# A two-layer LoRA kernel on eight cores: first transfers in another order, A_down transposes inside the second layer, and half of the residual added into w0

## The chip, the cores and the metric

The kernel runs on the 8 cores of one Trainium2 chip. Every core does the same work on its own 8 sequences of 32 tokens (256 tokens), and no core waits for another. The metric is the device time of the slowest core in microseconds; the time of a kernel is the median of its runs.

## The reference, cut to what matters

```python
# layer 0, per token x (512), one adapter per sequence, rank 16
x = x + (x @ base_weight.T + base_bias + (x @ A0[id0].T) @ B0[id0].T)
# layer 1, F = 1376, rank 16, another adapter per sequence
gate = x @ W_gate.T + 0.5 * (x @ A_gate[id1].T) @ B_gate[id1].T
up   = x @ W_up.T   + 0.5 * (x @ A_up[id1].T)   @ B_up[id1].T
act  = silu(gate) * up
x = x + act @ W_down.T + 0.5 * (act @ A_down[id1].T) @ B_down[id1].T
```

All of it is float32. The inputs are 64 sequences of 32 tokens; the adapters are picked per sequence from 32 (layer 0) and 16 (layer 1).

## The kernel before, in words

**Layout.** Activations stand transposed: 128 features on the partitions, 4 blocks k of them, 256 tokens in the free dimension. A float32 product is made of three matmuls of the fp32r type: each operand is split into a high part (ACT casts it, `wgu_split`, `w0_split` and so on) and the rest (DVE subtracts the high part, `wgu_rest` and so on), and PE adds lo x hi, hi x lo and hi x hi into PSUM. F is padded to 11 tiles j of 128.

**Layer 0.** `w0_tiles(k)` and `w0_rows(k, m)` add base_weight x into the four `out_bank`s, one per block m of outputs. The residual is added on PE by an identity matrix: 4 times `ident` x x_lo and `ident` x x_hi (lines 665 to 667 of the kernel before). The low rank part needs the gathered rows of A0, which PE transposes (`a0T_bank`), a rank product into `rank_bank`, a mask per sequence, and `b_rows`. ACT and DVE then read `out_bank` plus bias into `x1_parts`, high part and rest ("x_parts" below).

**Layer 1.** For each j: gate and up weights (`gu_weights(j, s)`; for j = 0 lines 702 to 707), 12 matmuls each; the low rank part (`gu_ranks(j)`, 6 matmuls); silu on ACT, the product `h_raw` on DVE, its split; the down projection (`down_rows`) and its rank product (`down_ranks`). Three gu_banks take turns, so j = 3 overwrites the bank of j = 0 and waits for h_raw of j = 0 (line 573). Below, g0, u0, g1 and so on are the gate and up weights of tile j, d0 the down weights.

**The gathered rows of A_gate, A_up and A_down** come through GpSimd's indirect DMAs and are turned by PE: `agu_transposes` (8 tiles) and `ad_transposes` (11 tiles, in lots of 4, 4 and 3). Before, the A_down lots use the three gu_banks, and stand in layer 0: the first two ahead of `b_rows(0)`, the third behind `b_rows(3)`. ACT and DVE copy them out as high part and rest (`ad_split`, `ad_rest`), in five pieces.

**What sets the order.** Each engine's program is written out by hand and runs in order; semaphores join them. DMAs go through three queues: SP's (x rows and ids, w0, mask, then all gate, up and down tiles in the order g0 u0 g1 u1 d0 g2 u2 d1 g3 u3 ...), ACT's (x in three cuts, const), and GpSimd's (gathers of a0, A_gate/A_up, b0, A_down, then the first and the rest of the B rows). The memsets `issued(n)` count the gathers issued, and SP waits on that count at four places so that the loads do not run ahead of the gathers. Before the rest of the B rows GpSimd waits for gate tile 1 (line 236).

Of the kernel before, what the change touches and what calls it, by code (L numbers as in the profile page):

```python
# [24 lines left out]
P = 128  # L25
# [20 lines left out]
FOLDED = J - 2  # L46


def lora_ffn_program(nc, t, outT):
    ctx = ExitStack()  # L50
    with ctx:  # L51
# [31 lines left out]
        tick = sb("tick", [P, 6])  # L83
# [35 lines left out]
        adT_bank = gu_bank  # L119
# [42 lines left out]
        w0_hi_ready, w0_lo_ready, w0_used = sem("w0_hi_ready"), sem("w0_lo_ready"), sem("w0_used")  # L162
        a0T_done, a0T_hi_ready, a0T_lo_ready = sem("a0T_done"), sem("a0T_hi_ready"), sem("a0T_lo_ready")
# [22 lines left out]
        @block.sync  # L186
        def _(sp):

            def load_w0(k):
                sp.dma_start(w0_raw[:, k, :], t["w0"][k - 1]).then_inc(w0_in[k], 16)  # L190

            sp.dma_start(rows_sb[:], t["rows"]).then_inc(rows_in, 16)
            sp.dma_start(w0_raw[:, 0, HALVES[0]], t["w0_first"][0]).then_inc(w0_first_in[0], 16)
            sp.dma_start(w0_raw[:, 0, HALVES[1]], t["w0_first"][1]).then_inc(w0_first_in[1], 16)
            load_w0(1)
            sp.wait_ge(gathered, 1)
            load_w0(2)
            load_w0(3)
            sp.dma_start(mask_sb, t["mask"]).then_inc(mask_in, 16)

            pieces = [(j, s, arrived[j]) for j in range(J) for s, arrived in enumerate((gate_in, up_in, wd_in))]
            pieces.sort(key=lambda piece: piece[0] + 2 * (piece[1] == 2))
            for n, (j, s, arrived) in enumerate(pieces):
                if n in (0, 2, 4, 7):
                    sp.wait_ge(gathered, {0: 2, 2: 4, 4: 5, 7: 6}[n])
                sp.dma_start(ffn_raw[:, j, s], t["ffn"][j, s]).then_inc(arrived, 16)  # L206
            for tiles in OUT_CUTS:
                for m in range(*tiles):
                    sp.wait_ge((out_even_ready, out_odd_ready)[m % 2], m // 2 + 1)
                sp.dma_start(outT[:, slice(*tiles), :], out_sb[:, slice(*tiles), :]).then_inc(out_done, 16)  # L210
            sp.wait_ge(out_done, 16 * len(OUT_CUTS))

        @block.gpsimd
        def _(pool):
            def gather(dst, arrived, table, rows):

                nc.gpsimd.indirect_dma_start(dst, None, table, bass.IndirectOffsetOnAxis(rows.bitcast(U32), 0)  # L217
                                             ).then_inc(arrived, 16)

            def issued(n):  # L220
                nc.gpsimd.memset(tick[:, n:n + 1], 0.0).then_inc(gathered, 1)  # L221

            ids0, ids1 = rows_sb[:, 0, 0:1], rows_sb[:, 0, 1:2]
            cut = BGU_FIRST * 2 * P
            pool.wait_ge(row_ready, 1)
            gather(a0_raw[:], a0_in, t["a0"], ids0)
            issued(0)
            gather(a_raw[:, 0:2 * H], agu_in, t["a_gu"], ids1)
            issued(1)
            gather(b0_raw[:], b0_in, t["b0"], ids0)  # L230
            issued(2)
            gather(a_raw[:, 2 * H:], ad_in, t["a_d"], ids1)
            issued(3)
            gather(b_raw[:, 0:cut], b_in[0], t["b_first"], ids1)
            issued(4)
            pool.wait_ge(gate_in[1], 16)
            gather(b_raw[:, cut:], b_in[1], t["b_rest"], ids1)
            issued(5)

        @block.scalar  # L240
        def _(act):
            for i, cut in enumerate(X_CUTS):
                act.dma_start(x_raw[:, slice(*cut)], t[f"x{i}"]).then_inc(x_in[i], 16)
            act.dma_start(const_sb[:], t["const"]).then_inc(const_in, 16)
            act.wait_ge(zeroed, 1)
            nc.scalar.activation(silu_sb[0][:, 0:1], zeros[:], ACT.Silu)

            def w0_split(k):
                act.wait_ge(w0_in[k], 16)
                nc.scalar.copy(w0_tile(k)[0], w0_raw[:, k, :]).then_inc(w0_hi_ready, 1)  # L250
# [52 lines left out]
            for half, own in enumerate(HALVES):  # L303
                act.wait_ge(w0_first_in[half], 16)
                nc.scalar.copy(w0_tile(0)[0][:, own], w0_raw[:, 0, own]).then_inc(w0_hi_ready, 1)  # L305
                x_split(half)
            w0_split(1)
            x_split(2)
# [5 lines left out]
            w0_split(3)  # L314
            act.wait_ge(b0_in, 16)
            nc.scalar.copy(bw_hi[:], b0_raw[:]).then_inc(bw_hi_ready, 1)
            t_split(1)
# [3 lines left out]
            ad_split(0)  # L321
# [7 lines left out]
            ad_split(1)  # L329
            ad_split(2)  # L330
            wgu_split(1, 0)
            wgu_split(1, 1)
            ad_split(3)
            ad_split(4)
            bgu_split(0)
            wgu_split(2, 0)
            act.wait_ge(rankgu_done, 1)
            parts = rank_bank[:].rearrange("p (q part n) -> p q part n", q=NQ, part=2)
            nc.scalar.copy(ranklo_sb[:], parts[:, :, 1]).then_inc(ranklo_ready, 1)
            wgu_split(2, 1)  # L340
            bgu_split(1)
            for s in range(2):
                act.wait_ge(tgu_raw_ready, s + 1)
                nc.scalar.copy(tgu_hi[:, s], tgu_raw[:, s]).then_inc(tgu_hi_ready, 1)
            bgu_split(2)
            wd_split(0)
# [34 lines left out]
        def _(dve):  # L381
# [4 lines left out]
            def w0_rest(k):  # L386
                dve.wait_ge(w0_hi_ready, k + 2)
                hi, lo = w0_tile(k)
                rest(lo, w0_raw[:, k, :], hi).then_inc(w0_lo_ready, 1)

# [51 lines left out]
            for half, own in enumerate(HALVES):  # L442
# [3 lines left out]
                x_rest(half)  # L446
            w0_rest(1)
            x_rest(2)
            w0_rest(2)
            dve.wait_ge(a0T_hi_ready, 1)  # L450
# [3 lines left out]
            dve.wait_ge(bw_hi_ready, 1)  # L454
            rest(bw_lo[:], b0_raw[:], bw_hi[:]).then_inc(bw_lo_ready, 1)
# [3 lines left out]
            t_rest(1)  # L459
            agu_rest(0)  # L460
            agu_rest(1)
            wgu_rest(0, 0)
            ad_rest(0)
# [8 lines left out]
            ad_rest(1)  # L472
            ad_rest(2)
            wgu_rest(1, 0)
            wgu_rest(1, 1)
            ad_rest(3)
            ad_rest(4)
            bgu_rest(0)
            wgu_rest(2, 0)
            dve.wait_ge(ranklo_ready, 1)  # L480
            parts = rank_bank[:].rearrange("p (q part n) -> p q part n", q=NQ, part=2)
            nc.vector.tensor_tensor(ranksum_sb[:], parts[:, :, 0], ranklo_sb[:], ALU.add).then_inc(ranksum_ready, 1)
            dve.wait_ge(ranksum_ready, 1)
# [9 lines left out]
            wgu_rest(2, 1)  # L493
# [4 lines left out]
            bgu_rest(2)  # L498
            wgu_rest(3, 0)
# [45 lines left out]
        def _(pe):  # L545
# [119 lines left out]
            for m in range(KT):  # L665
                mm(out_tile(m), ident[:], x_lo[:, m])
                mm(out_tile(m), ident[:], x_hi[:, m])
# [16 lines left out]
            pe.wait_ge(ad_in, 16)  # L684
            ad_transposes(0, 4)
            pe.wait_ge(agu_lo_ready, 1)
            ad_transposes(4, 8)
# [8 lines left out]
            pe.wait_ge(agu_lo_ready, 2)  # L696
            ad_transposes(8, J)


            pe.wait_ge(ad_lo_ready, 1)  # L700
# [7 lines left out]
            pe.wait_ge(ad_lo_ready, 3)  # L708
# [9 lines left out]
            last.then_inc(rankgu_done, 1)  # L718
            gu_weights(1, 1)
            pe.wait_ge(ad_lo_ready, 5)  # L720
            gu_weights(2, 0)
            gu_weights(2, 1)
            pe.wait_ge(tgu_lo_ready, 2)
# [89 lines left out]
```

## Time and profile before

| what | value |
|---|---|
| median of 3 runs (lowest to highest) | 91.17 us (91.11 to 91.39) |
| the profiled execution, its own time | 90.28 us |
| its span on the slowest core (core 1); all cores | 88.7 us; 87.9 to 88.7 us |
| PE busy, span | 77.5 us, 87% |
| DVE, ACT, GpSimd busy | 51.8, 44.6, 6.7 us |
| DMA | 14.54 MB, mean 164 GB/s over the span |
| chain that ended last | PE 56%, DMA 28%, GpSimd 5% |

The profile is of one execution, read on the slowest core unless another is named; the time of that execution is the span plus what lies around it. Times in the views are from the span's start. A timeline row gives the start, the duration, the engine, the line and the operation with its tile; in brackets stands the idle time of the engine before it and what ended it. Matmuls overlap, so the distance of two starts tells more than a duration. A line can be that of a helper: all matmuls have line 547, all high parts of gate and up tiles line 258.

### The profile page before, as it was taken

The page shows a single profiled execution, that of the slowest core. Times are in us where ns is not written, and L with a number is a line of the kernel's source. Part 1 is how long each engine was busy: PE and PEld are TensorE (multiplying, and loading weights), DVE is VectorE, ACT ScalarE, POOL GpSimd, SP SyncE. Part 2 cuts the span into 40 slices and gives each one's busy share as a digit, 9 for nine tenths or more (in the row PEclk, how much of TensorE's full clock was granted, in tenths as well). Part 3 has the DMA queues.
Part 4 walks back from the last instruction along what each step waited for, and adds up shares of the span by engine and source line. Part 5 has one row for each costly group of instructions (what it writes and reads, how often), then busy time and mean ns, then how long its engine had stood idle before and what let it go on. Part 6 is the DMA issues. An engine that isn't in the chain of part 4 may idle for free.

```text
span 88.7 us, 1974 instructions; the slowest of 8 cores (87.9 to 88.7 us)
## 1 busy us (share of the span) xinstructions
PE 77.5 (87%) x619; PEld 76.3 (86%) x619; DVE 51.8 (58%) x109; ACT 44.6 (50%) x101; POOL 6.7 (8%) x16
## 2 busy tenths in 40 slices
PE   0007999959999999799999999999999999999970
PEld 0006899959999999699999999999999999999960
DVE  2022555476995395899999919868292421625330
ACT  0633624387890575768977728274470503433140
POOL 0098600000400000000000000000000000000000
DMA  0779999999529789999999920000000000000014
GB/s 1 159 203 285 218 336 288 296 303 369 211 74 337 201 269 302 362 305 315 296 349 343 368 107 4 0 0 7 0 4 0 0 0 0 0 7 0 0 68 168
DMA packets 7513, 14.54 MB, mean 164 GB/s; under 512 B 976, under 2 KB 2000, under 8 KB 7376
## 3 DMA queue, kind: packets, MB, share of 16 engines
q1 hardware_dynamic: 6192, 10.36, 36.7%
q0 software_dynamic: 736, 3.47, 12.5%
q10 hardware_dynamic: 576, 0.59, 2.9%
q8 instruction: 5, 0.08, 0.4%
q14 instruction: 4, 0.03, 0.1%
HBM read 13.90 MB, written 0.52 MB: 163 GB/s over the span
## 4 chain that ended last, share of the span: by engine, by line
PE 56%; DMA 28%; POOL 5%; issue 4%; POOLq 1%; DVE 1%; ACT 1%; SPq 0%; DVEq 0%; ACTq 0%
PE gu_bank L547 34%; DMA ffn_raw<-ffn_dram 25%; PE out_bank L547 20%; POOL a_raw L217 3%; DMA rows_sb<-rows_dram 3%; PE rank_bank L547 2%; POOLq L51 1%; POOL b_raw L217 1%; ACT wgu_hi L258 1%; POOL tick L221 1%; DVE x_raw L541 1%; DVE h_raw L417 0%; ACT silu_sb L285 0%; SPq L206 0%; DVE rows_sb L433 0%
## 5 line engine op out<-in xcount | busy, mean ns | idle before, releaser
L547 PE MATMUL gu_bank<-x_parts,wgu_hi 128*128 128x256 f32 x176 | 25.3, 284 | 0.5 <-DVE h_raw L417 0.5
L547 PEld LDWEIGHTS gu_bank<-x_parts,wgu_hi 128*128 128x128 f32 x176 | 23.0, 192 | 0.7 <-issue 0.7
L547 PE MATMUL out_bank<-h_parts,wd_hi 128*128 128x256 f32 x88 | 16.4, 283 | 0.0
L384 DVE TENSOR_TENSOR wgu_lo<-ffn_raw,wgu_hi 128x512 fp32r<-128x512 f32 x22 | 15.1, 689 | 2.0 <-ACT wgu_hi L258 1.3
L547 PE MATMUL gu_bank<-x_parts,wgu_lo 128*128 128x256 f32 x88 | 15.2, 284 | 0.0
L258 ACT CAST wgu_hi<-ffn_raw 128x512 fp32r<-128x512 f32 x22 | 13.6, 622 | 1.2 <-DMA ffn_raw<-ffn_dram 1.1
L547 PEld LDWEIGHTS out_bank<-h_parts,wd_hi 128*128 128x128 f32 x88 | 13.7, 192 | 0.0
L547 PEld LDWEIGHTS gu_bank<-x_parts,wgu_lo 128*128 128x128 f32 x88 | 12.6, 192 | 0.0
L547 PE MATMUL out_bank<-h_parts,wd_lo 128*128 128x256 f32 x44 | 12.5, 283 | 0.0
L417 DVE TENSOR_TENSOR h_raw<-gu_bank,silu_sb 128x256 f32<-128x256 f32 x11 | 4.6, 422 | 11.6 <-ACT silu_sb L285 11.6
L285 ACT ACTIVATE silu_sb<-gu_bank 128x256 f32<-128x256 f32 x11 | 4.2, 381 | 13.7 <-PE gu_bank L547 13.7
L547 PE MATMUL out_bank<-x_hi,wgu_hi 128*128 128x256 f32 x16 | 4.5, 374 | 7.0 <-ACT x_hi L301 6.5
L547 PEld LDWEIGHTS out_bank<-x_hi,wgu_hi 128*128 128x128 f32 x16 | 3.2, 254 | 7.5 <-issue 7.5
L547 PEld LDWEIGHTS out_bank<-h_parts,wd_lo 128*128 128x128 f32 x44 | 8.4, 192 | 0.0
L384 DVE TENSOR_TENSOR wd_lo<-ffn_raw,wd_hi 128x512 fp32r<-128x512 f32 x11 | 7.5, 686 | 0.8 <-ACT wd_hi L270 0.8
L291 ACT CAST h_parts<-h_raw 128x256 fp32r<-128x256 f32 x11 | 4.5, 408 | 5.3 <-DVE h_raw L417 5.3
L270 ACT CAST wd_hi<-ffn_raw 128x512 fp32r<-128x512 f32 x11 | 6.8, 618 | 0.4 <-PE out_bank L547 0.3
L384 DVE TENSOR_TENSOR wgu_lo<-w_raw,wgu_hi 128x512 fp32r<-128x512 f32 (+1 forms) x5 | 2.9, 583 | 6.0 <-ACT wgu_hi L305 4.2
L547 PE MATMUL gu_bank<-tgu_hi,bgu_lo 128*128 128x256 f32 x22 | 6.2, 283 | 0.0
L547 PE MATMUL gu_bank<-tgu_lo,bgu_hi 128*128 128x256 f32 x22 | 6.2, 283 | 0.0
L547 PE MATMUL gu_bank<-tgu_hi,bgu_hi 128*128 128x256 f32 x22 | 6.2, 283 | 0.0
L384 DVE TENSOR_TENSOR h_parts<-h_raw,h_parts 128x256 fp32r<-128x256 f32 x11 | 4.7, 425 | 1.6 <-ACT h_parts L291 1.6
(105 smaller groups left out, 117.4 us busy)
## 6 DMA issues: line engine op xcount, KB each, us to landing
ffn_raw<-ffn_dram SPq DMA_DIRECT2D x33, 256.0 KB, 10.5
w_raw<-w_dram SPq DMA_DIRECT2D x3, 256.0 KB, 7.1
x_raw<-x_dram ACTq DMA_DIRECT2D x2, 128.0 KB, 3.4
w_raw<-w_first_dram SPq DMA_DIRECT2D x2, 128.0 KB, 5.0
x_raw<-x_dram ACTq DMA_DIRECT2D x1, 256.0 KB, 6.2
out_dram<-x_raw SPq DMA_DIRECT2D x1, 256.0 KB, 2.3
out_dram<-x_raw SPq DMA_DIRECT2D x2, 128.0 KB, 1.8
mask_sb<-mask_dram SPq DMA_DIRECT2D x1, 128.0 KB, 8.3
```

The lines of the kernel that those rows point to most:

```text
L51: with ctx:
L217: nc.gpsimd.indirect_dma_start(dst, None, table, bass.IndirectOffsetOnAxis(rows.bitcast(U32), 0)).then_inc(arrived, 16)
L221: nc.gpsimd.memset(tick[:, n:n + 1], 0.0).then_inc(gathered, 1)
L258: nc.scalar.copy(wgu_hi[j % WRING][:, s], ffn_raw[:, j, s]).then_inc(wgu_hi_ready, 1)
L270: nc.scalar.copy(wd_hi[j % RING][:], ffn_raw[:, j, 2]).then_inc(wd_hi_ready, 1)
L285: nc.scalar.activation(silu_sb[j % RING][:], gu_tile(j, 0), ACT.Silu).then_inc(silu_ready, 1)
L291: nc.scalar.copy(h_parts[j % RING][:, 0], h_raw[j % RING][:]).then_inc(h_hi_ready, 1)
L384: return nc.vector.tensor_tensor(lo, raw, f32(hi), ALU.subtract)
L417: nc.vector.tensor_tensor(h_raw[j % RING][:], gu_tile(j, 1), silu_sb[j % RING][:], ALU.mult).then_inc(h_raw_ready, 1)
L541: nc.vector.tensor_scalar(out_sb[:, m, :], out_tile(m), bias_sb[:, m:m + 1], None, ALU.add).then_inc(out_odd_ready, 1)
L547: return nc.tensor.matmul(out, w, v, start=start, stop=stop, skip_group_check=True)
```

## The change

Three things change together.

1. **First transfers.** x moves from ACT's queue to SP's, except its second cut; the first half of w0[0] moves to ACT's; const moves to SP's. GpSimd gathers b0 second and A_gate/A_up third. SP's waits on the gathers become 3, 4 and 5 instead of 2, 4, 5 and 6, and the last gather waits for gate tile 0 instead of 1.
2. **A_down.** Its transposes leave layer 0. The lots stand behind the weights of j = 0, behind the rank matmuls of layer 1, and behind the weights of j = 2; they use gu_bank 2 twice and then rank_bank. ACT's and DVE's copies move with them.
3. **Residual.** For k = 2 and 3, DVE adds the identity into the diagonal 128x128 square of w0[k] before it is split, and PE drops 4 of its 8 identity matmuls. ACT's split of those tiles waits for DVE.

Also, t is split ahead of b0 on ACT and DVE.

```diff
-        adT_bank = gu_bank
+        adT_bank = [gu_bank[2], gu_bank[2], rank_bank]
...
             sp.dma_start(rows_sb[:], t["rows"]).then_inc(rows_in, 16)
-            sp.dma_start(w0_raw[:, 0, HALVES[0]], t["w0_first"][0]).then_inc(w0_first_in[0], 16)
+            load_x(0)
             sp.dma_start(w0_raw[:, 0, HALVES[1]], t["w0_first"][1]).then_inc(w0_first_in[1], 16)
             load_w0(1)
+            load_x(2)
+            sp.dma_start(const_sb[:], t["const"]).then_inc(const_in, 16)
             sp.wait_ge(gathered, 1)
...
-                if n in (0, 2, 4, 7):
-                    sp.wait_ge(gathered, {0: 2, 2: 4, 4: 5, 7: 6}[n])
+                if n in (0, 2, 4):
+                    sp.wait_ge(gathered, {0: 3, 2: 4, 4: 5}[n])
...
+            gather(b0_raw[:], b0_in, t["b0"], ids0)
+            issued(1)
             gather(a_raw[:, 0:2 * H], agu_in, t["a_gu"], ids1)
-            issued(1)
-            gather(b0_raw[:], b0_in, t["b0"], ids0)
             issued(2)
...
-            pool.wait_ge(gate_in[1], 16)
+            pool.wait_ge(gate_in[0], 16)
             gather(b_raw[:, cut:], b_in[1], t["b_rest"], ids1)
-            issued(5)
...
-            for i, cut in enumerate(X_CUTS):
-                act.dma_start(x_raw[:, slice(*cut)], t[f"x{i}"]).then_inc(x_in[i], 16)
-            act.dma_start(const_sb[:], t["const"]).then_inc(const_in, 16)
+            act.dma_start(w0_raw[:, 0, HALVES[0]], t["w0_first"][0]).then_inc(w0_first_in[0], 16)
             act.wait_ge(zeroed, 1)
             nc.scalar.activation(silu_sb[0][:, 0:1], zeros[:], ACT.Silu)
+            act.dma_start(x_raw[:, slice(*X_CUTS[1])], t["x1"]).then_inc(x_in[1], 16)
...
+                if k >= FIRST_FOLDED:
+                    act.wait_ge(w0_folded, k - FIRST_FOLDED + 1)
                 nc.scalar.copy(w0_tile(k)[0], w0_raw[:, k, :]).then_inc(w0_hi_ready, 1)
...
             wgu_split(0, 0)
-            ad_split(0)
             wgu_split(0, 1)
...
-            ad_split(1)
-            ad_split(2)
             wgu_split(1, 0)
             wgu_split(1, 1)
-            ad_split(3)
-            ad_split(4)
-            bgu_split(0)
+            ad_split(0)
             wgu_split(2, 0)
+            wgu_split(2, 1)
             act.wait_ge(rankgu_done, 1)
...
-            wgu_split(2, 1)
-            bgu_split(1)
+            ad_split(1)
+            ad_split(2)
+            bgu_split(0)
...
             bgu_split(2)
+            ad_split(3)
+            ad_split(4)
             wd_split(0)
...
+            def w0_fold(k):
+                own = w0_raw[:, k, k * P:(k + 1) * P]
+                dve.wait_ge(w0_in[k], 16)
+                nc.vector.tensor_tensor(own, own, ident_raw, ALU.add).then_inc(w0_folded, 1)
...
+            w0_fold(2)
             w0_rest(2)
+            w0_fold(3)
             dve.wait_ge(a0T_hi_ready, 1)
...
-            for m in range(KT):
+            for m in range(FIRST_FOLDED):
                 mm(out_tile(m), ident[:], x_lo[:, m])
                 mm(out_tile(m), ident[:], x_hi[:, m])
...
-            pe.wait_ge(ad_in, 16)
-            ad_transposes(0, 4)
-            pe.wait_ge(agu_lo_ready, 1)
-            ad_transposes(4, 8)
             pe.wait_ge(bw_lo_ready, 1)
...
-            pe.wait_ge(agu_lo_ready, 2)
-            ad_transposes(8, J)
-            pe.wait_ge(ad_lo_ready, 1)
             pe.wait_ge(wgu_lo_ready, 2)
...
             last.then_inc(wgu_used, 2)
-            pe.wait_ge(ad_lo_ready, 3)
+            pe.wait_ge(agu_lo_ready, 2)
+            pe.wait_ge(ad_in, 16)
+            ad_transposes(0, 4)
             gu_weights(1, 0)
...
             last.then_inc(rankgu_done, 1)
+            pe.wait_ge(ad_lo_ready, 1)
+            ad_transposes(4, 8)
             gu_weights(1, 1)
-            pe.wait_ge(ad_lo_ready, 5)
+            pe.wait_ge(ad_lo_ready, 3)
             gu_weights(2, 0)
             gu_weights(2, 1)
+            pe.wait_ge(ranksum_ready, 1)
+            ad_transposes(8, J)
             pe.wait_ge(tgu_lo_ready, 2)
```

DVE's copies (`ad_rest`, `wgu_rest`) move as ACT's do.

**SP's queue, from its first DMA to d0,** before (w_raw is w0, x_raw the tokens, ffn_raw the gate, up and down tiles):

```order
L192 DMA rows_sb<-rows_dram 128x4
L193 DMA w_raw<-w_first_dram 128x256
L194 DMA w_raw<-w_first_dram 128x256
L190 DMA w_raw<-w_dram 128x512
L190 DMA w_raw<-w_dram 128x512 [waits gathered]
L190 DMA w_raw<-w_dram 128x512
L199 DMA mask_sb<-mask_dram 128x256
L206 DMA ffn_raw<-ffn_dram 128x512 [waits gathered]
L206 DMA ffn_raw<-ffn_dram 128x512
L206 DMA ffn_raw<-ffn_dram 128x512 [waits gathered]
L206 DMA ffn_raw<-ffn_dram 128x512
L206 DMA ffn_raw<-ffn_dram 128x512 [waits gathered]
```

and now:

```order
L197 DMA rows_sb<-rows_dram 128x4
L195 DMA x_raw<-x_dram 128x256
L199 DMA w_raw<-w_first_dram 128x256
L192 DMA w_raw<-w_dram 128x512
L195 DMA x_raw<-x_dram 128x512
L202 DMA const_sb<-const_dram 128x132
L192 DMA w_raw<-w_dram 128x512 [waits gathered]
L192 DMA w_raw<-w_dram 128x512
L206 DMA mask_sb<-mask_dram 128x256
L213 DMA ffn_raw<-ffn_dram 128x512 [waits gathered]
L213 DMA ffn_raw<-ffn_dram 128x512
L213 DMA ffn_raw<-ffn_dram 128x512 [waits gathered]
```

Two transfers of x and const stand ahead of w0[2], and the mask and the tiles behind them; the wait ahead of g0 is now for the third gather.

**PE, where layer 0 ends and the weights of j = 0 begin** (t_hi with bw are the last b_rows, a_raw against const_sb the A_down transposes, wgu with x_parts the weights), before:

```order
L547 MATMUL out_bank<-t_lo,bw_hi 128x256
L547 MATMUL out_bank<-t_hi,bw_hi 128x256
L596 MATMUL gu_bank<-const_sb,a_raw 128x128 [waits agu_lo_ready]
L596 MATMUL gu_bank<-const_sb,a_raw 128x128 x2
L547 MATMUL gu_bank<-x_parts,wgu_lo 128x256 [waits ad_lo_ready,wgu_lo_ready,x1_lo_ready]
L547 MATMUL gu_bank<-x_parts,wgu_hi 128x256 x2
L547 MATMUL gu_bank<-x_parts,wgu_lo 128x256
```

and now the end of the same weights:

```order
L567 MATMUL gu_bank<-x_parts,wgu_lo 128x256
L567 MATMUL gu_bank<-x_parts,wgu_hi 128x256 x2
L616 MATMUL gu_bank<-const_sb,a_raw 128x128 [waits agu_lo_ready,ad_in]
L616 MATMUL gu_bank<-const_sb,a_raw 128x128 x3
L567 MATMUL gu_bank<-x_parts,wgu_hi 128x256 [waits wgu_hi_ready]
L567 MATMUL gu_bank<-x_parts,wgu_hi 128x256 x7
L567 MATMUL gu_bank<-x_parts,wgu_lo 128x256 [waits wgu_lo_ready]
L567 MATMUL gu_bank<-x_parts,wgu_lo 128x256 x3
```

The transposes stood ahead of the first weights and now stand behind them. The last lot, ahead of the ranks of j = 0 to 2 (tgu with bgu), now reads

```order
L567 MATMUL gu_bank<-x_parts,wgu_lo 128x256 [waits wgu_lo_ready]
L567 MATMUL gu_bank<-x_parts,wgu_lo 128x256 x3
L616 MATMUL rank_bank<-const_sb,a_raw 128x128 [waits ranksum_ready]
L616 MATMUL rank_bank<-const_sb,a_raw 128x128 x2
L567 MATMUL gu_bank<-tgu_hi,bgu_lo 128x256 [waits tgu_lo_ready,bgu_lo_ready]
L567 MATMUL gu_bank<-tgu_lo,bgu_hi 128x256
```

where before the rank matmuls followed the weights of j = 2 at once.

**ACT, up to silu of j = 0** (wgu_hi2 are the casts of g2 and u2; a0T_hi, a0T_lo and x_hi are here the places that hold copies of A_down), before:

```order
L258 CAST wgu_hi2<-ffn_raw 128x512
L339 COPY ranklo_sb<-rank_bank 128x256
L258 CAST wgu_hi2<-ffn_raw 128x512
L264 CAST bgu_hi1<-b_raw 128x256
L344 CAST tgu_hi<-tgu_raw 128x256 x2
L264 CAST bgu_hi2<-b_raw 128x256
L270 CAST wd_hi0<-ffn_raw 128x512
L258 CAST wgu_hi0<-ffn_raw 128x512 x2
L285 ACTIVATE silu_sb0<-gu_bank0 128x256
```

and now:

```order
L344 COPY ranklo_sb<-rank_bank 128x256
L286 CAST a0T_hi<-gu_bank2 128x4x64
L286 CAST a0T_lo<-gu_bank2 128x4x64
L271 CAST bgu_hi0<-b_raw 128x256
L350 CAST tgu_hi<-tgu_raw 128x256 x2
L271 CAST bgu_hi1<-b_raw 128x256
L271 CAST bgu_hi2<-b_raw 128x256
L286 CAST x_hi<-rank_bank 128x2x64
L286 CAST x_hi<-rank_bank 128x2x128
L277 CAST wd_hi0<-ffn_raw 128x512
L265 CAST wgu_hi0<-ffn_raw 128x512 x2
L292 ACTIVATE silu_sb0<-gu_bank0 128x256
```

Two copies of the last A_down lot (x_hi from rank_bank) now stand ahead of the casts of d0, g3 and u3 and of silu, and the copies of the middle lot behind the rank copy. Both casts of tile 2, one of which was behind that copy, have gone ahead of it.

## Rows read from the trace of the kernel before

**Rows 1.** Chain that ended last, core 1: start us, us, what.

```profile
24.48 9.63 DMA ffn_raw<-ffn_dram
...
35.44 0.38 ACT silu_sb L285
...
35.92 0.43 DVE h_raw L417
...
36.49 3.82 PE gu_bank L547 x30
```

**Rows 2.** Timeline of PE, core 1, from 11 to 34 us.

```profile
11.36 1.05 PE L547 MATMUL out_bank<-x_hi,wgu_lo 128*128 128x256 f32 x4
...
16.14 0.64 PE L547 MATMUL out_bank<-x_hi,wgu_lo 128*128 128x256 f32 x4
...
18.57 0.28 PE L547 MATMUL out_bank<-x_hi,wgu_hi 128*128 128x256 f32 x1
19.77 1.07 PE L596 MATMUL gu_bank<-const_sb,a_raw 128*128 128x128 f32 x8 [0.93 <-DMA a_raw<-a_d_dram,rows_sb]
20.60 0.36 PE L547 MATMUL out_bank<-t_hi,bw_lo 128*128 128x256 f32 x1
...
22.82 0.49 PE L596 MATMUL gu_bank<-const_sb,a_raw 128*128 128x128 f32 x3
23.07 0.36 PE L547 MATMUL gu_bank<-x_parts,wgu_lo 128*128 128x256 f32 x1
...
33.62 0.28 PE L547 MATMUL gu_bank<-tgu_hi,bgu_lo 128*128 128x256 f32 x1
```

**Rows 3.** Instructions on ffn_raw: DMAs issued at 7.9, and at 11.8 and 12.5 us, with landings.

```profile
L206 SPq DMA_DIRECT2D ffn_raw<-ffn_dram x1: 642/642/642, 7.9 to 7.9; - x1
...
DMA to landing us min/median/max: 13.0/13.0/13.0
...
L206 SPq DMA_DIRECT2D ffn_raw<-ffn_dram x2: 548/622/697, 11.8 to 12.5; - x2
...
DMA to landing us min/median/max: 12.3/12.3/12.4
```

**Rows 4.** Timeline of ACT, core 1, from 20 to 26 us.

```profile
20.50 0.59 ACT L279 CAST ad_first<-gu_bank 128x512 fp32r<-128x512 f32 x1 [0.96 <-PE gu_bank L596]
20.98 0.62 ACT L258 CAST wgu_hi<-ffn_raw 128x512 fp32r<-128x512 f32 x1
...
23.45 0.37 ACT L279 CAST a0T_hi<-gu_bank 128x256 fp32r<-128x256 f32 x1
...
23.97 1.17 ACT L258 CAST wgu_hi<-ffn_raw 128x512 fp32r<-128x512 f32 x2
25.01 0.57 ACT L279 CAST x_hi<-gu_bank 128x128 fp32r<-128x128 f32 x2
25.43 0.45 ACT L264 CAST bgu_hi<-b_raw 128x256 fp32r<-128x256 f32 x1
```

**Rows 5.** Timelines of ACT and PE on core 7, one row each.

```profile
21.56 0.62 ACT L258 CAST wgu_hi<-ffn_raw 128x512 fp32r<-128x512 f32 x1 [1.00 <-DMA ffn_raw<-ffn_dram]
...
23.51 0.36 PE L547 MATMUL gu_bank<-x_parts,wgu_lo 128*128 128x256 f32 x1 [0.50 <-DVE x_parts L467]
```

**Rows 6.** Stretches of one us, core 1: busy by engine, PEclk, DMA share, GB/s.

```profile
11.00:12.00 1.00, 1.00 (x7) 1.00 (x7) 0.62 (x2) 0.28 (x1) 0.00 (x0) 1.00 1.03 312
20.00:21.00 1.00, 1.00 (x11) 1.00 (x10) 0.52 (x1) 0.51 (x2) 0.00 (x0) 1.00 1.04 377
```

**Rows 7.** Timeline of DVE, core 1.

```profile
24.54 0.41 DVE L384 TENSOR_TENSOR a0T_lo<-gu_bank,a0T_lo 128x256 fp32r<-128x256 f32 x1
```

**Rows 8.** Instructions on b_raw, core 1: gathers issued at 9.5 and 23.0 us, with landings.

```profile
L217 POOL DMA_INDIRECT b_raw<-b_first_dram,rows_sb x1: 937/937/937, 9.5 to 9.5; - x1
...
DMA to landing us min/median/max: 12.4/12.4/12.4
...
DMA to landing us min/median/max: 8.4/8.4/8.4
```

## What I expect of the change

> **What bounds the kernel now.** I read the page first, then the chain of waits, the timeline of each engine from 17 to 37 us, and the landings of single transfers. The span is 88.7 us and the profiled execution took 90.28 us, 1.58 more. From 36.49 us, where PE starts the gate weights of j=3 (here "g3"), PE follows itself to the end of the chain [rows 1]. So the place to argue about is what sets g3's start; 52.2 us follow it whatever happens before, since the change touches nothing there.
>
> Ahead of g3 PE loses time twice on this core. At 18.7 us it waits for the gathered A_down rows and transposes eight tiles of them at 19.77; the four b_rows, the last three transposes, and at 23.07 the first gate and up weights (j=0, "gu0") follow without a hole [rows 2]. At 35.8 it waits for h_raw, whose chain goes back over silu to the DMA that brings gate 3 [rows 1].
>
> The first hole looks like 1.1 us to be had. What is late next? gu0 needs both halves of weight tile 0. The up half ("u0") is issued at 7.9 us and takes 13.0, so it lands at 20.9 [rows 3], and ACT's cast of it starts at 20.98 [rows 4]. ACT then makes the four x_parts and DVE the rests. On core 7 this path is bare: ACT waits 1.00 us for the DMA, casts at 21.56, and PE, idle until then for x_parts, starts gu0 at 23.51, 1.95 us after the cast [rows 5]. On core 1 the cast plus 1.95 is 22.93, and gu0 starts at 23.07. **u0's landing is the second bound, 0.14 us behind the first.** DMA is full around it: share 1.04 and 377 GB/s in the 21st microsecond [rows 6].
>
> **The change, part by part.** *The 11 A_down transposes move behind gu0; four identity matmuls go.* Before gu0, PE loses the wait and the eight transposes (20.60 against 18.69, where the last w0 matmul, at 18.57, makes room; warm matmuls start 0.12 apart, (0.64 - 0.28) / 3 of the four at 16.14 [rows 2]: 1.91 us), the three others (0.25), and 4 x 0.12 = 0.48 of identity work. It would finish b_rows at 22.82 - 1.91 = 20.91, or 20.43 with the last. I cost all this at nothing: gu0 has to wait for u0's cast + 1.95 = 22.93. The cover is 2.0 us; that is also how much the reordered first transfers, the two folds on DVE (one of which puts the a0T rest behind w0[3]'s landing) and the exchange of b0 and t may make layer 0 late without any price.
>
> *Where the transposes go they are bare.* PE runs gu0, 4 transposes, g1, the rank matmuls, 4 transposes, u1, g2, u2, 3 transposes, and then the ranks of j=0 to 2. Eight took from 19.77 to 20.60 [rows 2], 0.104 each: 11 cost **1.14 us**.
>
> *A new wait before g2.* The second four lie in gu_bank 2, which g2 overwrites, so g2 waits for their copies. ACT's copy follows the end of four transposes by 0.33 (19.77 + 0.41 against 20.50 [rows 4], rounded up). From the first of two copies at 23.45 [rows 4] to the end of the second rest, 24.54 + 0.41 [rows 7], is 1.50, and DVE's release of PE costs 0.15 (35.92 + 0.42 against 36.49 [rows 1]). PE has u1 to do meanwhile, 12 x 0.12 = 1.44. The wait is 0.33 + 1.50 + 0.15 - 1.44 = **0.54 us**. Its cover (u1) is counted; without it, it would be 1.98.
>
> *ACT's queue ahead of silu.* g3 needs h_raw(0), so silu(0). ACT now first copies the last three transposes, then casts wd(0), g3 and u3, then silu(0). Those casts were ready to run early before; now they are queued behind a copy that waits for PE. From the end of the transposes: 0.33, the two copies 0.42 (25.01 to 25.43 [rows 4]), three casts of 128x512 at 0.52 (23.97 to 25.01 is two [rows 4]), and silu's start to g3 1.05 (35.44 to 36.49 [rows 1]): **3.36 us**. PE has 18 rank matmuls in it, 2.16, so the hole at g3 is 1.20, against about 0.7 that the late gate 3 costs now.
>
> *Transfers.* The bytes ahead of u0 are the same: x2 and const come over from ACT's queue, x0 and one half of w0 change places. The five gathers still stand beside it. SP's wait ahead of g0 is for one gather more, but the queue still holds w0 and the mask then. ACT's new wait for the fold holds the a0T copy behind it, inside the 2.0 us. So I leave u0 where it is. The wait for the sixth gather's issue goes and that gather is issued after gate 0 instead of gate 1; it now runs beside u1 to u2. u2 lands at 24.8 now (12.5 + 12.3 [rows 3]), and its cast stands on ACT ahead of the copies that g2 waits for. By the chain above g2 starts at 22.93 + 2.88 (gu0) + 1.44 (g1) + 1.80 (rank matmuls) + 1.44 (u1) + 0.83 (eight transposes) + 0.54 = 31.9. From u2's landing to it are a cast and a rank copy (0.52 each at most) and the 1.50 + 0.15 above, 2.7: u2 may land until 29.2. At best the gather delays it by nothing; at worst by all of its 8.4 us [rows 8], to 33.2, 4 us too late. I take nothing: its 1152 KB (2304 columns) at 377 GB/s [rows 6] are 3.1 us, and 27.9 is covered. Gate 3, the cause of today's hole, hides behind ACT's queue, early or not.
>
> **The sum, core 1.** gu0 at 22.93. The work from gu0 to the ranks took 23.07 to 33.62, 10.55 [rows 2]: 33.48. Transposes 1.14: 34.62. Wait 0.54: 35.16. ACT's queue 3.36: g3 at 38.52, against 36.49: **+2.03 us**. Core 7, with u0 0.58 later, comes to 39.10, +2.61; the spans of all cores lie within 0.8 us now, so either may be the slowest. I take +2.0: 92.3 beside the profiled 90.28, and on the median of the runs, 91.17, which lies 0.9 above that execution, **93.2 us**. Bounds of the case: with the 0.54 gone and half of the 1.20 hidden, +0.9 (92.1); core 7 with u0 0.2 to 0.3 later, +2.9 (94.0).
>
> **The rivals.** *1. u0 lands at least 2 us earlier (other side).* If, at the new order of gathers, the small b0 rows instead of the A_gate/A_up rows run beside w0[2] and w0[3], SP's queue could get ahead. It decides from a cast of u0 at 19.0 (20.98 - 1.98). PE then starts gu0 when b_rows end, 20.43, 2.5 before 22.93, and the sum is -0.5: 90.7. For it: DMA is what is late, and the order of the first eight transfers is new. Against: with DMA full [rows 6], u0 can only come earlier by what gathers give up, 2 us at 377 GB/s or some 750 KB of their 2240; and u0's issue now waits for the third gather. Faster 0.17; about equal, with u0 1.7 to 2.3 earlier, 0.10.
>
> *2. u0 lands later.* x2 and const leave a queue of their own for SP's, so two more transfers stand ahead of u0 in its queue, and one queue fewer shares with the gathers. At worst all of the fifth gather goes first: it lands at 9.5 + 12.4 = 21.9 [rows 8], 1.0 after u0. That gives +3.0: 94.2; chance 0.14. The Trainium skill's page "DMA: Bandwidth & Descriptors", section "Queues, rings and completion order", says that each DMA engine goes round the queues that have work, a packet at a time; by that rule fewer queues mean a larger share for the gathers, which is this rival. No run here shows it yet.
>
> *3. PE's clock falls in the hole before gu0.* PE would be idle from 20.4 or 20.9 to 22.9, longer than any hole it now has after 12 us. Four matmuls took 1.05 at 11.36, and 0.64 at 16.14 [rows 2], with the granted clock shown as 1.00 at 11 to 12 us as at 20 to 21 [rows 6]; 256 columns at the first spacing fit the lower level, 1.2 GHz. (1.05 - 0.64) / 4 = 0.10 on each of gu0's 24 matmuls is 2.5 more: +4.5, 95.7. Against: after the hole of 1.1 us at 18.7 the spacing stayed 0.12. Chance 0.07. The page "TensorE: Matmul & The Clock Gate" of the Trainium skill, Part 1, holds that inactivity puts the array back to half clock; the trace has shown that only at the start.
>
> *4. ACT's queue is no bound,* because the casts overlap more than I count and g2 doesn't wait: only the transposes stay: g3 at 22.93 + 10.55 + 1.14 + 2.16 + 0.15 = 36.93: +0.4, 91.6. Against: ACT's order is fixed by the program. Chance 0.10.
>
> **How the numbers follow.** Forecast (92.1 to 94.0) 0.42, rival 2 0.14, rival 3 0.07, rival 4 0.10, rival 1 0.17 faster and 0.10 equal. A measurement of this kernel tells about 0.3%, 0.27 us. Rival 4 is on the edge of that and counts as slower. Faster 0.17, same 0.10, slower 0.73. For 8 in 10 the range leaves out rival 3 and the faster half of rival 1: 90.9 to 94.5. The forecast's own is 92.1 to 94.0.
>
> **What would show it.** Right: ACT idle for a DMA just before the second weight cast, gu0 about 1.95 after that cast, a hole of 2 us before gu0 and none at the A_down rows; 0.5 before g2; silu(0) more than 2 us after the last three transposes and a hole of about 1.2 before g3, on every core. Wrong: u0's cast before 19.5, or g3 before 36.5, or rank matmuls that run into g3 without a hole.

## The result, and the profile after

The changed kernel takes **95.01 us** (94.95 to 95.10, 4 runs) against 91.28 us (91.11 to 91.66) for the kernel before beside it: ratio 1.0401, 95% interval 1.0357 to 1.0444. It is slower by 3.7 us; the forecast was 2.0, with a range up to 94.5. The profiled execution took 95.03 us, with a span of 93.5 us on core 3. Executions that took over 1.5% longer than the fastest of their kernel, or in which a whole die ran slower at a lower clock, are left out of the ratios and intervals, though not of the medians, and with them some in which the clock of a single core had fallen.

All cores, after (span, mean granted clock of TensorE):

```profile
core 0: 91.1 us, clock 1.000
core 1: 93.0 us, clock 0.982
core 2: 92.3 us, clock 1.000
core 3: 93.5 us, clock 0.963
core 4: 93.1 us, clock 0.982
core 5: 90.9 us, clock 1.000
core 6: 91.2 us, clock 1.000
core 7: 90.9 us, clock 0.996
```

Before, all spans lay within 0.8 us. Now three cores are 2 us behind four others, and these three have the lower clock; core 2 has lost time without it (see below). The chain that ended last, core 3 (start us, us, what), to be held against [rows 1]:

```profile
8.70 11.99 DMA ffn_raw<-ffn_dram
20.77 0.63 ACT wgu_hi L265
...
22.73 5.46 PE gu_bank L567 x24
...
33.91 0.43 DVE a0T_lo L393
...
39.06 1.15 ACT wgu_hi L265 x2
40.21 0.29 ACT silu_sb L292
40.60 0.44 DVE h_raw L432
41.17 3.83 PE gu_bank L567 x30
```

The steps are those of the forecast: u0's DMA, its cast, gu0; the copies that g2 waits for; ACT's casts ahead of silu; h_raw; g3. One entry doesn't fit: gu0's 24 matmuls take 5.46 us, not 2.88. ACT on core 3, answering [rows 4, 5]:

```profile
20.77 0.62 ACT L265 CAST wgu_hi<-ffn_raw 128x512 fp32r<-128x512 f32 x1 [2.29 <-DMA ffn_raw<-ffn_dram]
21.30 1.56 ACT L333 ACTIVATE x_parts<-out_bank,const_sb 128x256 fp32r<-128x256 f32 x4
...
38.12 0.54 ACT L286 CAST x_hi<-rank_bank 128x128 fp32r<-128x128 f32 x2 [1.57 <-PE rank_bank L616]
38.54 0.63 ACT L277 CAST wd_hi<-ffn_raw 128x512 fp32r<-128x512 f32 x1
39.06 1.15 ACT L265 CAST wgu_hi<-ffn_raw 128x512 fp32r<-128x512 f32 x2
40.10 0.40 ACT L292 ACTIVATE silu_sb<-gu_bank 128x256 f32<-128x256 f32 x1
```

ACT waits 2.29 us for u0 and casts it at 20.77; gu0 follows 1.96 later (forecast 1.95). The second half shows d0, g3 and u3 queued behind the copies of the last A_down lot. PE on core 3, answering [rows 2]:

```profile
19.68 0.28 PE L567 MATMUL out_bank<-t_hi,bw_hi 128*128 128x256 f32 x1
22.73 0.55 PE L567 MATMUL gu_bank<-x_parts,wgu_lo 128*128 128x256 f32 x1 [2.77 <-DVE x_parts L486]
23.08 0.63 PE L567 MATMUL gu_bank<-x_parts,wgu_hi 128*128 128x256 f32 x2
23.50 0.41 PE L567 MATMUL gu_bank<-x_parts,wgu_lo 128*128 128x256 f32 x1
...
34.58 1.19 PE L567 MATMUL gu_bank<-x_parts,wgu_hi 128*128 128x256 f32 x8 [0.43 <-DVE a0T_lo L393]
...
41.17 1.07 PE L567 MATMUL gu_bank<-x_parts,wgu_hi 128*128 128x256 f32 x7 [0.99 <-DVE h_raw L432]
```

and on core 5:

```profile
20.52 0.28 PE L567 MATMUL out_bank<-t_hi,bw_hi 128*128 128x256 f32 x1
22.41 0.36 PE L567 MATMUL gu_bank<-x_parts,wgu_lo 128*128 128x256 f32 x1 [1.61 <-DVE x_parts L486]
22.61 0.40 PE L567 MATMUL gu_bank<-x_parts,wgu_hi 128*128 128x256 f32 x2
22.84 0.28 PE L567 MATMUL gu_bank<-x_parts,wgu_lo 128*128 128x256 f32 x1
```

Compare the starts: from the second to the third row of gu0, two matmuls, core 3 needs 0.42 us and core 5 0.23. Stretches of one us on core 3 (busy by engine, then PEclk, DMA share, GB/s), where [rows 6] had 1.00:

```profile
21.00:22.00 1.00, 0.00 (x0) 0.00 (x0) 0.51 (x1) 1.00 (x3) 0.00 (x0) 1.00 0.99 338
22.00:23.00 1.00, 0.27 (x1) 0.30 (x2) 1.00 (x4) 1.00 (x4) 0.00 (x0) 0.53 1.02 334
23.00:24.00 1.00, 1.00 (x6) 1.00 (x6) 1.00 (x3) 0.94 (x2) 0.00 (x0) 0.50 1.23 351
...
28.00:29.00 1.00, 1.00 (x7) 1.00 (x7) 0.00 (x0) 0.00 (x0) 0.00 (x0) 0.55 0.90 292
29.00:30.00 1.00, 1.00 (x11) 1.00 (x10) 0.19 (x1) 0.88 (x2) 0.00 (x0) 1.00 1.01 293
```

PE did nothing in the 22nd microsecond (x0); from about 22 to 29 us the granted clock is 0.50, the lower level of 1.2 GHz. That is rival 3 of the prediction.

On the five cores that kept their clock gu0 starts at 22.31 to 23.34 us and g3 at 38.56 to 39.80. On cores 0 and 6 g3 follows gu0 by 15.66 and 15.67 us; the forecast's terms make 38.52 - 22.93 = 15.59. On core 3 it is 18.44, 2.78 more; on cores 1 and 4 17.17 and 17.23, 1.5 to 1.6 more. The four executions show the lower clock on cores 1, 3, 4; on 4 to 7; on 2, 3, 4; on 0, 2, 5. No core is special, but **the time is that of the slowest of eight, and in every one of the four some core falls.**

### The profile page after: what moved, and what is told of

The parts are those of the page before. It is cut to its first block, busy times and chain, and to the rows that moved or that the text cites. A ratio compares the mean times of both kernels' runs of the same rounds, so it can differ in the third digit from the quotient of the medians.

```text
span 93.5 us, 1970 instructions; the slowest of 8 cores (90.9 to 93.5 us)
## 1 busy us (share of the span) xinstructions
PE 80.5 (86%) x615; PEld 79.2 (85%) x615; DVE 52.5 (56%) x111; ACT 44.8 (48%) x101; POOL 6.6 (7%) x15
## 4 chain that ended last, share of the span: by engine, by line
PE 67%; DMA 13%; issue 6%; SPq 4%; ACT 3%; DVE 2%; ACTq 0%; DVEq 0%
PE gu_bank L567 43%; PE out_bank L567 19%; DMA ffn_raw<-ffn_dram 13%; PE rank_bank L567 4%; ACT wgu_hi L265 2%; PE gu_bank L616 1%; SPq L192 1%; SPq L195 1%; DVE x_parts L486 1%; DVE x_raw L561 1%; SPq L206 0%; DVE h_raw L432 0%; SPq L202 0%; DVE a0T_lo L393 0%; SPq L199 0%
## 5 line engine op out<-in xcount | busy, mean ns | idle before, releaser
L567 PE MATMUL gu_bank<-x_parts,wgu_hi 128*128 128x256 f32 x176 | 27.9, 297 | 1.4 <-DVE h_raw L432 1.0
L567 PEld LDWEIGHTS gu_bank<-x_parts,wgu_hi 128*128 128x128 f32 x176 | 25.1, 205 | 1.8 <-issue 1.8
L567 PE MATMUL gu_bank<-x_parts,wgu_lo 128*128 128x256 f32 x88 | 16.3, 297 | 2.8 <-DVE x_parts L486 2.8
L567 PEld LDWEIGHTS gu_bank<-x_parts,wgu_lo 128*128 128x128 f32 x88 | 13.6, 204 | 2.9 <-issue 2.9
L567 PE MATMUL out_bank<-h_parts,wd_lo 128*128 128x256 f32 x44 | 12.5, 283 | 0.0
## 6 DMA issues: line engine op xcount, KB each, us to landing
ffn_raw<-ffn_dram SPq DMA_DIRECT2D x33, 256.0 KB, 12.5
```

Of the source, the lines that this page charges most:

```text
L567: return nc.tensor.matmul(out, w, v, start=start, stop=stop, skip_group_check=True)
```

## The experiments

The theory after this result: (a) the terms of the forecast's sum are right; (b) what is over them is the clock's fall in the hole before gu0; (c) all of the loss comes from A_down's move. Each ratio is to the kernel before on the same chip: e1 to e8 on one chip (kernel before 90.5 us), e9 to e11 on another (90.49).

**e1. The hole filled.**

```diff
             b_rows(3, l0_done)
+            for _ in range(12):
+                mm(gu_tile(0, 0), ident[:], x_hi[:, 0], start=True)
```

> The changed kernel with 12 more matmuls of identity x x_hi[0] between the last b_rows and the weights of j=0. They write gu_bank 0, which the weights then start afresh, so the output stays the same; at 0.12 us each they take 1.44 us of the 1.6 to 2.9 us for which PE is idle there. Theory (the clock falls in that hole): the hole shrinks to 0.2 to 1.5 us, gu0's matmuls keep 0.12 us on all cores, granted clock 0.99 to 1.00 everywhere, spans 90.9 to 92.0, and the time is 92.8 us (92.3 to 93.2). Rival (the lower clock on some cores has another cause, e.g. the load of eight cores or of DMA): 1 to 4 cores still at about 0.98, time 94.8 to 95.2. Rival 2 (the hole has nothing to do with it and the fill costs): 95.5 or more.

Measured: 92.84 us, ratio 1.0307 (1.0212 to 1.0401); the changed kernel on the same chip is at 1.0445 (e5). All eight cores have clock 1.000, spans 90.1 to 91.0. PE on core 3:

```profile
19.57 0.28 PE L567 MATMUL out_bank<-t_hi,bw_hi 128*128 128x256 f32 x1
19.69 1.60 PE L567 MATMUL gu_bank<-x_hi,ident 128*128 128x256 f32 x12
22.70 0.36 PE L567 MATMUL gu_bank<-x_parts,wgu_lo 128*128 128x256 f32 x1 [1.41 <-DVE x_parts L486]
22.90 0.40 PE L567 MATMUL gu_bank<-x_parts,wgu_hi 128*128 128x256 f32 x2
23.13 0.28 PE L567 MATMUL gu_bank<-x_parts,wgu_lo 128*128 128x256 f32 x1
```

The same core, nearly the same end of b_rows and start of gu0 as in the changed kernel, and 0.23 for two matmuls again. In four executions no core was below 0.995, where 9 of 24 had fallen in three executions of the changed kernel, and 6 of 24 in three of e5. Twelve needless matmuls made the kernel faster: every execution of e1 (92.59 to 93.53 us) is below every one of e5 (93.54 and more), though the intervals of the two ratios overlap. The hole was the cause of these falls.

That 92.84 is the expected time is chance, for this chip is faster: 92.3 to 93.2 of 91.28 would be 1.011 to 1.021. The falls went as expected, but the ratio went down by 0.014 and not by 0.024. On cores 1, 2, 4 and 7 the twelve matmuls leave no hole, and gu0 starts at 22.39 us on the mean of the cores instead of 22.15 in e5.

**e2 and e3. A_down's move undone, and alone.** e2 is the changed kernel with the transposes and their copies as before; e3 is the kernel before with that part alone (the diff of part 2 above, backwards and forwards).

> The changed kernel with the second part undone: the A_down transposes and their copies stand in layer 0 as before; the new order of the first transfers, the two folds and t ahead of b0 stay. Theory (all of the loss comes from A_down's move, and u0's landing sets gu0 whatever the first transfers do): the transposes fill PE until x_parts are there, no hole over 1.3 us before gu0, all cores at 1.00, g3 at 36.0 to 36.8, time 91.2 us (90.7 to 91.7). Rival (the transfers themselves make u0 or gate 3 later): gu0 0.5 to 2 us later, time 91.8 to 93. Rival (they help once the transposes are out of the way): below 90.7.

> The kernel before with the second part alone: A_down's transposes and copies moved, transfers and the eight identity matmuls as before. Theory (this part does all the harm, and the clock falls where the hole is long): identity matmuls shorten the hole before gu0 by 0.5 us and layer 0 is as late as before, so the hole is 1.2 to 2.3 us; warm cores as in the changed kernel (spans 90.5 to 91.3); one or two cores may still fall; time 92.5 without a fall and 94.8 with one; I expect 94. Rival (the transfers or folds make half of the loss): 92 or less with no core at a lower clock.

Measured, e2: 89.75 us, 0.9946 (0.9897 to 0.9994), a little better than the theory. PE starts the A_down transposes at 18.2 to 19.6 us instead of 19.2 to 20.0, although it waits longer for the rows (on core 1 1.92 us, [rows 2] had 0.93), no core of the profile falls, and g3 starts at 34.5 to 36.0. e3: 93.0 us, 1.0272 (1.0153 to 1.0391), no core below 0.997 in its profile, holes before gu0 of 0.50 to 1.35. g3 follows gu0 by 15.66 to 15.68 us on **every** core, against 12.70 (core 0) and 13.42 (core 1) before: the forecast's transposes, wait and ACT queue, without the clock. The theory had 92.5 of 91.28, 1.013, for an execution without a fall. The measured ratio is above that: on core 6, the slowest, u0's cast comes at 21.35 and g3 at 38.97, 2.5 after the 36.49 of [rows 1]. In one of the four executions (94.70 us) core 2 fell to 0.982.

So (c) holds, with a twist: the parts don't add. The move alone costs 2.7%; on top of the other two it takes 0.9946 to about 1.04. Four matmuls less and the new first transfers end layer 0 sooner (the last b_rows at 20.3 us on the mean of the cores in e5, 20.9 in e3), while gu0, which waits for u0, starts no sooner (22.15 and 21.97), so that the hole, 0.50 to 1.35 us in e3, is 1.61 to 2.82 in the changed kernel (0.93 to 2.38 in e5), and there the clock falls.

**e4. ACT's order.**

```diff
             bgu_split(2)
-            ad_split(3)
-            ad_split(4)
             wd_split(0)
             wgu_split(3, 0)
             wgu_split(3, 1)
+            ad_split(3)
+            ad_split(4)
```

DVE's rest of g3 likewise goes ahead of its two.

> The changed kernel with ACT's casts of d0, g3 and u3 ahead of the copies of the last A_down lot (and DVE's rest of g3 ahead of theirs). Theory (the hole of 1.0 us before g3 is ACT's queue behind the last three transposes): the hole falls to 0.2 or less on all cores, silu(0) comes 1.3 to 1.6 us earlier, time 94.0 us (93.7 to 94.2), since the clock still falls before gu0. Rival (g3's or u3's landing, or h_raw's chain, holds g3 as well): the hole stays at 0.7 to 1.0 with a DMA as its end, time 94.7 to 95.1.

Measured: 92.63 us, 1.0213 (1.0109 to 1.0318), where 94.0 of 91.28 would be 1.030; three cores at 0.981. PE on core 0 has no hole left ahead of g3:

```profile
37.05 0.28 PE L567 MATMUL gu_bank<-tgu_hi,bgu_hi 128*128 128x256 f32 x1
37.17 1.12 PE L567 MATMUL gu_bank<-x_parts,wgu_hi 128*128 128x256 f32 x8
```

From the ranks to g3 it is 2.24 us on this core; in the changed kernel 3.39. The 1.15 answers to the forecast's 1.20. The clock fell as expected, on cores 1, 2 and 7 (holes of 1.89, 2.41 and 2.01 us), and not on core 5 with 2.14.

**e5. The changed kernel again.**

> The changed kernel as it is, beside the next three on one chip. Theory (the fall is a matter of the hole before gu0, and falls on some cores in each execution, not on fixed ones): 2 to 4 of 8 cores at 0.96 to 0.985 in each execution, other cores than before, warm cores' spans 90.5 to 92.0, cold ones' 92 to 93.5, time 1.035 to 1.045 of the kernel before. Rival (cores 1, 3 and 4 are slow cores of one chip): the same three, or none on another chip, and the time 1.02 to 1.03.

Measured: 94.52 us, 1.0445 (1.0298 to 1.0592). The profile has one core at 0.982 (core 4, the longest hole, 2.38), where at least two were expected; two other executions have cores 2, 6, 7 and 2, 4. The rival of three bad cores is out.

**e6. The first B rows gathered later.**

```diff
+            pool.wait_ge(up_in[0], 16)
             gather(b_raw[:, 0:cut], b_in[0], t["b_first"], ids1)
-            issued(4)
-            pool.wait_ge(gate_in[0], 16)
...
-                if n in (0, 2, 4):
-                    sp.wait_ge(gathered, {0: 3, 2: 4, 4: 5}[n])
+                if n in (0, 2):
+                    sp.wait_ge(gathered, {0: 3, 2: 4}[n])
```

> The changed kernel with GpSimd's gather of the first B rows (512 KB) held back until u0 has landed, and SP's wait on it taken out. Theory (DMA is full, and u0's landing sets gu0): u0 lands up to 512 KB / 377 GB/s = 1.4 us earlier; I expect 0.5 to 1.4; gu0 as much earlier; the hole before it is 0.5 to 2 us and fewer cores fall (0 to 1 of 8); warm spans 89.5 to 90.8, time 1.5 to 2.5 us below the changed kernel on this chip. Rival (u0 is held by its own queue, not by the gathers): u0's landing within 0.3 us, time the same. Rival (the B rows then come too late): a hole of over 1 us at the ranks of j=0, ended by that DMA.

Its time is inconclusive: two executions gave 91.96 and 92.73, with core 4 at 0.978 in the second; the two others, 95.96 and 97.28 with cores 2 and 3 at 0.895 and 0.864, say nothing of the change, so there is no interval. The profile answers the question. ACT on core 1, in e5 and then in e6:

```profile
20.45 0.62 ACT L265 CAST wgu_hi<-ffn_raw 128x512 fp32r<-128x512 f32 x1 [1.20 <-DMA ffn_raw<-ffn_dram]
```

```profile
19.14 0.62 ACT L264 CAST wgu_hi<-ffn_raw 128x512 fp32r<-128x512 f32 x1 [0.49 <-DMA ffn_raw<-ffn_dram]
```

u0's cast is 1.31 us earlier here; the mean of gu0's start over the cores goes from 22.15 to 21.43, holes are 0.50 to 1.36, no core of the profile falls. The gathers' share of a full DMA does hold u0, as the forecast assumed. Which gather it is stays open, for the edit holds back the last one too (issued at 21.0 us on core 1 instead of 17.6).

**e7. The filling and ACT's order together.**

> The changed kernel with both the 12 filling matmuls before gu0 and ACT's casts of d0, g3 and u3 ahead of the last A_down copies. Theory (the two losses are separate and add): no core below 0.99, no hole before g3, spans 89.0 to 90.3; 1.15 us less than with the fill alone, time 91.4 to 92.0 on the scale of a kernel before at 90.5 (ratio 1.010 to 1.018); what stays is the 1.14 us of bare transposes, the 0.4 before g2, less the gain of earlier layer 0. Rival (they overlap): the ratio stays at 1.02 to 1.03.

Measured: 91.90 us, 1.0174 (1.0059 to 1.0289), spans 88.9 to 90.1 and no core below 0.997 in the profile, no hole before g3. In one of the four executions (93.54 us) core 6 fell to 0.981 in spite of the filling; a hole of up to 1.61 us was left in the profile (core 3). The ratio is less than with either alone (1.0307, 1.0213), though the intervals overlap. With both losses gone the move still costs 2% over e2. From gu0 to g3 it is 14.45 to 14.60 us instead of e2's 12.70 to 12.72, which is the transposes and the wait before g2; the rest is put down to what is left of the hole, which is not shown.

**e8. The transposes in the hole.** A version that the readings point to; ACT's and DVE's order and the banks of the transposes change with it:

```diff
             b_rows(3, l0_done)
...
+            ad_transposes(0, 4)
+            ad_transposes(4, 8)
+            ad_transposes(8, J)
...
-            for k in range(KT):
-                for s in range(2):
+            for s in range(2):
+                for k in range(KT):
```

> A version that follows from the theory: first transfers and folds as in the changed kernel; the 11 A_down transposes directly behind the last b_rows (into gu_bank 1, 2 and rank_bank), that is into the hole before gu0; ACT and DVE make x_parts ahead of u0's cast and rest, and PE runs the 12 gate matmuls of j=0 before the 12 of up; the copies of A_down stand behind u0, g1 and u1. Theory: the hole is filled with work that must be done anyway (1.14 us) and the gate half of gu0 no longer waits for u0, so gu0 starts at 20.9 to 22.2, no core's clock falls, no hole before g2 and g3; g3 at 33.6 to 35.2, against 35.1 in the version without A_down's move; time 0.980 to 0.993 of the kernel before. Rival (u0's, g2's or u2's landing takes over, since transfers do not get earlier): a hole of 0.5 to 1.5 us at up 0, g2 or u2 and a ratio of 0.993 to 1.000.

Measured: 89.55 us, 0.9913 (0.9863 to 0.9964), faster than the kernel before, though not clear of e2 (0.9946). PE on core 1 has no hole:

```profile
19.86 0.28 PE L567 MATMUL out_bank<-t_hi,bw_hi 128*128 128x256 f32 x1
19.98 1.03 PE L616 MATMUL gu_bank<-const_sb,a_raw 128*128 128x128 f32 x8
20.85 0.49 PE L616 MATMUL rank_bank<-const_sb,a_raw 128*128 128x128 f32 x3
21.09 0.36 PE L567 MATMUL gu_bank<-x_parts,wgu_lo 128*128 128x256 f32 x1
```

gu0 starts at 21.00 to 22.46. The rival's point shows too: on cores 1 and 4 PE waits 0.35 and 0.26 us for the rest of u2.

**e9 and e10. The transfers alone, the fold alone** (parts 1 and 3 of the change, each put into the kernel before).

> The kernel before with the first part alone: order of the first transfers and gathers, t ahead of b0; A_down's transposes in layer 0, all eight identity matmuls, no fold. Both parts together (without A_down's move) gave 0.995 of before. Theory (the transfers bring the A_down rows, for which PE waits in layer 0, some tenths of a us earlier, and that is the gain): 0.993 to 0.998. Rival (the gain is the four identity matmuls): 0.998 to 1.002. On the steps of the prediction: u0's landing within 0.7 us of before's, no hole over 1.9 us before gu0, clocks at 1.00.

> The kernel before with the third part alone: DVE adds the identity into two squares of w0, PE drops 4 of 8 identity matmuls. Theory (the 0.48 us that PE saves only lengthens its wait for the A_down rows, so the cover is as the prediction had it): that wait 0.3 to 0.5 us longer than in the kernel before, gu0 and g3 within 0.2 us, ratio 0.998 to 1.002. Rival (the wait is not the bound on the slowest core): 0.994 to 0.998.

Measured, e9: 89.79 us, 0.9892 (0.979 to 0.9995). The reason that the theory gave is not borne out: the A_down rows land at 19.3 us on the mean of the cores that show it, and landed at 19.0 before. e10: 90.30 us, 0.9974 (0.9928 to 1.002). PE waits 1.72 us for the A_down rows on core 1 of e10 ([rows 2] had 0.93) and starts gu0 no earlier (22.9 on the mean of the cores, 23.0 before): there the saved matmuls only lengthen that wait, as forecast, though the ratio's interval holds the rival as well. In e9 the hole before g3 is gone, for gate 3 is there in time, while in e10 ACT still waits 0.47 for the DMA of u3 on core 1, which costs PE 0.1. That the dropped wait for the sixth gather is what helps gate 3 was not tried by itself.

**e11. The last gather later.** e8 with that gather behind gate tile 1, as before the change.

> The version with the transposes in the hole, and GpSimd's last gather again behind gate tile 1 instead of gate tile 0. Theory (with gate 0 that gather runs beside u1 to u2 and delays u2): u2 lands 0.5 to 2 us earlier, the small holes before up 2 (0.26 and 0.35 on two cores) go, the time is 0 to 0.3 us lower, ratio to before 0.988 to 0.992. Rival (the gather only trades places with gate 3): the same ratio within 0.002 and gate 3 later.

Measured: 88.99 us, 0.9823 (0.9746 to 0.9901), the fastest. From 15 to 84 us the timeline shows no hole of PE on any core. ACT on core 1, the cast of g2, in e8 and then in e11:

```profile
28.03 0.62 ACT L265 CAST wgu_hi<-ffn_raw 128x512 fp32r<-128x512 f32 x1 [3.13 <-DMA ffn_raw<-ffn_dram]
```

```profile
24.39 0.67 ACT L265 CAST wgu_hi<-ffn_raw 128x512 fp32r<-128x512 f32 x1
```

The cast no longer waits 3.13 us and comes 3.6 us earlier. Gate 3 lands at 26.2 to 27.5 us instead of 29.7 to 31.4, so the rival, by which it would be later, is out. The gather, let go at gate 0, had pushed the tiles behind it back. How much of the time's 0.9% that is, on another chip and with intervals that overlap, stays open.

## Why the prediction was wrong

- **u0 sets gu0, cast + 1.95: right.** 1.95 or 1.96 on every core. e6 moves u0, and gu0 with it.
- **Transposes, the wait before g2, ACT's queue: right in kind and size.** Their sum of 15.59 us from gu0 to g3 measured 15.66 where the clock held, and 15.66 to 15.68 in e3. PE's idle time before g2 was 0.41 to 0.43 on five cores; counted as in the forecast, from starts 0.12 apart, it is 0.58 on core 3 (forecast 0.54): u1's last four matmuls start at 33.52, g2 at 34.58. The hole at g3 was 1.15 (1.20).
- **The last gather costs nothing: too small.** u2 was taken to land at 27.9; core 5 casts it at 29.30 after 0.93 us of waiting for the DMA, past the 29.2 that the forecast could bear. There g2 waits 0.89, on cores 2 and 7 1.39 and 1.06. On the slowest core this is hidden.
- **The step that failed: the sum puts the hole before gu0 at nothing.** It says "I cost all this at nothing" and lets gu0's 24 matmuls follow each other by 0.12 (2.88 us). After the hole they took 5.46 on core 3, whose g3 came 2.78 us later for it, and cores 1 and 4 lost 1.5 to 1.6; with the hole filled (e1) no core fell. The prediction had this only as rival 3, with a chance of 0.07. That was weighed by one hole of 1.1 us after which the spacing stayed, though the forecast's own hole was 2.0 to 2.5 us and the measured ones 1.6 to 2.8. And it was priced for one core, while the time is that of the slowest of eight: a fall that came on three or four cores of eight came in every execution. The page "TensorE: Matmul & The Clock Gate" of the Trainium skill, Part 1, holds that inactivity puts the array back to half clock; the 0.53 and 0.50 on core 3 agree in kind, inside the kernel and not only at its start. The rival's price of 2.5 lies between the measured 1.5 and 2.8.
- **The account.** Forecast for the profiled execution: 92.3. Core 3's gu0 was 0.20 earlier than 22.93; gu0 to g3 was 15.66 instead of 15.59 where the clock held (core 0), and the fall 2.78 more; g3 to the end 52.33 instead of 52.2; what lies around the span 1.53 instead of 1.58. 92.3 - 0.20 + 0.07 + 2.78 + 0.13 - 0.05 = 95.03. The 0.9 that was added for the median did not recur: the median of after is its profiled time. Without a fall core 2 (92.3) would have been the slowest, at 93.8, inside the forecast's own range, and there by the last gather: its wait before g2 is 1.39 instead of 0.41 to 0.43. With the clock held by filling, e1 measures 1.0307 (1.0212 to 1.0401), where the forecast's 93.2 of 91.17 is 1.022: the time agrees with the other terms, within a wide interval.
- **Rivals 1, 2 and 4** did not decide: u0's cast, which now waits for the landing alone, is at 21.07 on the mean of the cores (20.36 to 21.63), and u0 landed at 20.78 on the mean before, so that it is about 0.2 later, not the 1.0 of rival 2 (on core 4 it is 1.15: 20.40 and 21.55). ACT's queue is a bound (e4).

## What to carry to other kernels

Work that is taken off the path ahead of a load leaves a hole in front of that load; before moving it, ask what TensorE does in that hole, for a clock that falls there is paid on the matmuls behind it, and on eight cores the worst draw counts. Work that must be done anyway and depends on nothing late (here the transposes) belongs into that hole, not behind it. And where engines run in order, a copy that waits for PE must not be put ahead of casts whose data is there.

## What the hardware did that was not expected

The clock's fall is not tied to the hole's length alone. In the profiles of the changed kernel, e4 and e5, 7 of the 10 cores that idled 1.89 to 2.82 us before gu0 lost it, and none of the 14 that idled 0.93 to 1.82. But in the changed kernel's profile core 2 idled 2.40 us and kept its clock, core 4 lost it after 2.31; in e4 core 1 lost it after 1.89 and core 5 kept it after 2.14. It can come late, too. Core 4 of the changed kernel, whose gu0 had started at 23.57 at full clock:

```profile
24.00:25.00 1.00, 1.00 (x11) 1.00 (x10) 1.00 (x3) 0.22 (x1) 0.00 (x0) 1.00 0.90 307
25.00:26.00 1.00, 1.00 (x8) 1.00 (x6) 0.20 (x1) 0.00 (x0) 0.00 (x0) 0.50 1.00 311
```

On core 3 it came while PE still idled (0.53 from 22 us) and lasted twice as long as on core 4. What decides between these was not found out.

A core can fall without this hole, too. Counted over all executions on record beside e1 to e11, some core has a clock of 0.96 to 0.98 in 6 of 39 of the kernel before, in 3 of 10 each of e2 and e8, in 1 of 4 each of e3, e6, e7 and e9, and in none of e1, e10 and e11 (4, 10 and 5); in the changed kernel and in e4 it is 4 of 4, in e5 3 of 4. No profile shows where the clock fell in the kernels other than the changed one, e4 and e5. The hole made the fall frequent; it is not its only occasion.
